# Graph network with two attention streams: the weighing on VectorE and the one-hot products on TensorE, each placed earlier in its step

## The edit

Two moves, both in `attention`, so in both layers. On TensorE the one-hot products of group p-mix go from behind the receivers' terms and part of the softmax products to the head of the step. On VectorE `weigh` goes from behind the scores and softmax work to right behind `add_windows`. No instruction is added, removed or resized, and no semaphore condition is altered.

```diff
--- before.py
+++ after.py
@@ -1430,6 +1430,15 @@
                     eng.matmul(aw_ps, g.ones_row[:, :], aw[:, 0:HD], start=True, stop=True).then_inc(aw_ok, 1)
 
                 def step(p):
+                    if (t := p.group(mix)) is not None:
+                        eng.wait_ge(msg_ok, t.n + 1)
+                        eng.wait_ge(hot_ok, t.n + 1)
+                        if (before := p.group(mix + 1)) is not None:
+                            eng.wait_ge(added, adds_through(before))
+                        for k in range(GT):
+                            ins = eng.matmul(win[:, P * k:P * k + P], msg[:, P * k:P * k + P], hot[t.pair][:, P * k:P * k + P],
+                                             start=True, stop=True)
+                        ins.then_inc(win_ok, 1)
                     if layer == 2 and (t := p.group(1)) is not None:
                         block0 = load_ints(nc, PE, g.block0, t.n, NB - 1)
                         eng.wait_ge(hotT_ok, 2 * t.n + 2)
@@ -1467,15 +1476,6 @@
 
                         eng.wait_ge(soft_ok, SOFT_OPS * k.c + 17)
                         eng.matmul(ends, hsel[:, :], spread[:, :, :].rearrange("s a q -> s (a q)"), start=True, stop=True).then_inc(ends_ps, 1)
-                    if (t := p.group(mix)) is not None:
-                        eng.wait_ge(msg_ok, t.n + 1)
-                        eng.wait_ge(hot_ok, t.n + 1)
-                        if (before := p.group(mix + 1)) is not None:
-                            eng.wait_ge(added, adds_through(before))
-                        for k in range(GT):
-                            ins = eng.matmul(win[:, P * k:P * k + P], msg[:, P * k:P * k + P], hot[t.pair][:, P * k:P * k + P],
-                                             start=True, stop=True)
-                        ins.then_inc(win_ok, 1)
                     if (k := p.chunk(soft)) is not None:
 
                         eng.wait_ge(soft_ok, SOFT_OPS * k.c + 3)
@@ -1681,6 +1681,7 @@
 
                 def step(p):
                     add_windows(p)
+                    weigh(p)
                     if layer == 2:
                         edge_scores(p)
                     else:
@@ -1692,7 +1693,6 @@
                         run_sum(k)
                     if (k := p.chunk(soft + 3)) is not None:
                         share(k)
-                    weigh(p)
                     places(p)
                     if (k := p.chunk(soft)) is not None:
                         run_max(k)
```

## What the kernel has to compute

```python
# layer 2: scores from node tables
e = leaky_relu(e_src[src] + e_dst[dst])
alpha = segment_softmax(e, dst)            # maximum with 0, sum + EPS
out = segment_sum(alpha[..., None] * h[src], dst)
# layer 3: scores from sender, receiver and edge features
e_att = nodes[senders] @ Ws + bs + edges @ We + be
recv = nodes[receivers] @ Wr + br
logits = mish(e_att + recv) @ attn_w + attn_b
w = segment_softmax(logits, receivers)
out = segment_sum(w * e_att, receivers)
```

## Where the time went without the edit

| what | us |
|---|---|
| median of 3 executions | 6146.63 (6140.89 to 6158.04) |
| the profiled execution | 6151.53 |
| its span | 6149.7 |
| VectorE busy | 4103.9 (67%) |
| TensorE busy | 4215.2 (69%) |
| GpSimd busy | 3942.3 (64%) |
| ScalarE busy | 2916.0 (47%) |

### Its profile

One profiled execution on the slowest core, in us unless ns is written; L12 is line 12 of the kernel. 1 busy time (PEld: TensorE's weight loads), 2 busy tenths in 40 slices (PEclk: granted clock), 3 DMA queues, 4 the chain that ended last, 5 costly groups with the idle time before them and its releaser, 6 DMA issues. The chain is left out here.

```text
span 6149.7 us, 89108 instructions
## 1 busy us (share of the span) xinstructions
PE 4215.2 (69%) x22663; PEld 3451.4 (56%) x22664; DVE 4103.9 (67%) x7351; ACT 2916.0 (47%) x4702; POOL 3942.3 (64%) x3442
## 2 busy tenths in 40 slices
PE   5146666665688888888837489988844777777762
PEld 4123333334566666666625489988834676776651
DVE  9369999995455555555534156555555788888875
ACT  0068888882244444444411033333321676777761
POOL 0367777774388888888840777777704766666633
PEclk5578999896688888888855555556566888888875
DMA  0186666763255555555533233333302433333321
GB/s 10 23 247 216 215 215 215 219 215 97 78 92 92 92 93 96 92 92 95 92 68 84 74 85 85 86 90 86 76 15 77 130 112 108 110 109 109 110 57 42
DMA packets 562705, 660.62 MB, mean 107 GB/s; under 512 B 132735, under 2 KB 411296, under 8 KB 562336
## 3 DMA queue, kind: packets, MB, share of 16 engines
q1 hardware_dynamic: 325090, 394.91, 20.9%
q0 software_dynamic: 197568, 223.52, 19.9%
q10 hardware_dynamic: 39776, 38.80, 2.1%
HBM read 519.55 MB, written 137.37 MB: 107 GB/s over the span
## 5 line engine op out<-in xcount | busy, mean ns | idle before, releaser
L1195 POOL DMA_INDIRECT sums<-fs_total_b,fs_to_b x392 | 617.7, 1576 | 119.9 <-issue 97.6
L1195 POOL DMA_INDIRECT sums<-fs_total_a,fs_to_a x392 | 612.2, 1562 | 119.6 <-issue 92.7
L1377 POOL DMA_INDIRECT at_V<-table,at_idx_a x392 | 411.8, 1051 | 200.6 <-issue 109.1
L1538 DVE TENSOR_TENSOR acc<-acc,psA 128x128 f32 x784 | 226.3, 289 | 467.9 <-PE psA L1476 448.5
L467 POOL DMA_INDIRECT G_a<-in_x,idx_a x392 | 406.4, 1037 | 203.9 <-issue 129.4
L1377 POOL DMA_INDIRECT at_V<-table,at_idx_b x392 | 407.3, 1039 | 200.2 <-issue 141.9
L467 POOL DMA_INDIRECT G_b<-in_x,idx_b x392 | 414.5, 1057 | 123.7 <-issue 123.7
L1377 POOL DMA_INDIRECT at_V<-table_heads,at_idx_a x392 | 386.3, 986 | 119.4 <-issue 118.8
L1377 POOL DMA_INDIRECT at_V<-table_heads,at_idx_b x392 | 384.6, 981 | 119.4 <-issue 117.3
L1476 PE MATMUL psA<-at_hot_a,at_msg 128*128 128x128 f32 x1568 | 335.6, 401 | 164.0 <-DVE at_msg L1583 163.6
L1155 DVE TENSOR_TENSOR fs_away<-fs_away,fs_first 128x8 f32<-128x8 f32 x98 | 16.4, 167 | 604.4 <-DMA sums<-fs_total_a,fs_to_a 302.6
(11 more groups left out here) (436 smaller groups left out, 12406.1 us busy)
## 6 DMA issues: line engine op xcount, KB each, us to landing
dist_a<-in_ew SPq DMA_DIRECT2D x49, 512.0 KB
dist_b<-in_ew SPq DMA_DIRECT2D x49, 512.0 KB
ef_a<-in_ef SPq DMA_DIRECT2D x49, 512.0 KB
ef_b<-in_ef SPq DMA_DIRECT2D x49, 512.0 KB
rows<-rows_sb_a SPq DMA_DIRECT2D x49, 512.0 KB
rows<-rows_sb_b SPq DMA_DIRECT2D x49, 512.0 KB
fs_row_a<-in_src SPq DMA_DIRECT2D x49, 512.0 KB
fs_row_b<-in_src SPq DMA_DIRECT2D x49, 512.0 KB
```

The lines of the kernel that those rows point to most:

```text
L1195: pool.indirect_dma_start(d["sums"][k % NA], bass.IndirectOffsetOnAxis(ap=to[t.slot][:, k:k + 1], axis=0), total[t.slot][:, P * k:P * k + ...
L1377: pool.indirect_dma_start(V[t.slot][:, k * W:(k + 1) * W], None, table, bass.IndirectOffsetOnAxis(ap=idx[t.pair][:, k:k + 1], axis=0)).the ...
L1538: eng.tensor_tensor(sums[:, cols], sums[:, cols], win[:, P * k:P * k + P], ALU.add).then_inc(added, 1)
```

## Expected

Gathers were taken to bound layer 2 (gain 0); in layer 3, VectorE's 10.8 us, GpSimd's 11.0 and some stalls made an 11.5 us step. Saving 1.35 us x about 85 groups, 6147 - 115 = 6030 us, range 5965 to 6115.

## Timing with the edit

The kernel now needs 1.9% more time.

The changed kernel took 6263.86 us (6257.21 to 6272.18, 4 executions) against 6151.18 us before: a ratio of 1.0188, 95% interval 1.0169 to 1.0207. It is slower by 1.9%. The span of its profiled execution is 6265.2 us.

A forecast was written before the change was run, and what follows sets the result against it.

The forecast's parts named there:

- Layer 2 is bound by the gathers, so the reordering is worth 0 there: Third stage's attention: GpSimd's gathers set the pace at 10.3 us a group; reordering VectorE and TensorE removes none, gain 0.
- In layer 3 the scores cover the one-hot products: Fourth stage's attention: with weighing right behind the additions, VectorE's scores' work covers TensorE's one-hot products, 3.2 us each.
- the 1.35 us of the forecast: Layer 3: time saved a group, x about 85 of 98 groups, 115 us in all.
- 11.5: Layer 3: forecast step in us, from VectorE's 10.8, GpSimd's 11.0 and some stalls in chunk steps; 12.86 before.
- GpSimd's waits for a weighing, 73 us: Layer 3: GpSimd's 73 us of waits, which the forecast put on the message buffer, were to shrink.
- The way to lose that the forecast named: Late ScalarE one-hot rows delay TensorE's other products: 0.5 us more on each of 98 groups, 6195 us; slower overall 0.09.

## Looking back

### Why the prediction was wrong

**The main cause.** The change made the kernel 113 us slower because on TensorE the small products of the softmax went behind the one-hot products and the receivers' terms, at a moment when VectorE has little else to do. In layer 2 VectorE waits for three of them (the transposed scores, the carried maxima, the ends of the sums) in every chunk of seven groups, 8.1, 7.2 and 8.0 us, 23 us a chunk where it had been 1 us; they were 162.7 us of idle time in a stretch of 600 us. With those three products put ahead of the receivers' terms, and nothing else altered, the kernel took 6126.0 us instead of 6263.9 us, and layer 2 went from 84.8 us a chunk back to 73.3 us, at 72.1 us before. The clock is not the reason: TensorE's was granted at 0.55 of full speed in that run's layer 2 and at 0.56 in the changed kernel's.

**"Layer 2 is bound by the gathers, so the reordering is worth 0 there" failed.** The pace of before was read rightly: eight gathers take 10.3 us, and a group took 10.3 us. But it was a bound from below. VectorE was busy for only 43 us of the 72 us of a chunk, and that was taken for slack that a reordering can't spend. It can: the three steps with softmax work in a chunk, which took 10.4 to 12.7 us on average from weighing to weighing, now take 15.6 to 17.7 us, and GpSimd's ring of 14 slots lets it run only two groups ahead of the weighing, which comes twelve groups behind the gather. The ring took up part of it, and then GpSimd waited: 60 us for weighed rows in 600 us, against 0.9 us before. The 134 us of layer 2 are the whole loss and more. The question not asked was which small products stand behind the moved one; the diff moves the one-hot products ahead of them, and their users on VectorE wait inside the same step.

Both engines took their work in the order of their lists. On TensorE the transposes of the scores, 0.63 us of work, started at 3920.43 us, only behind the last of the terms begun at 3916.82 us, though the scores that they read were written by 3913.95 us. The Trainium skill has this rule: in "TensorE: Matmul & The Clock Gate", section "Step-by-step: what each phase is for", it says that only weight loads are pulled ahead, while the matmuls stay in program order. The trace agrees. On VectorE no addition of the next step was run in the 5.9 us of idle time before 3921.17 us, though its one-hot products ended at 3917.0 us. The Trainium skill, in "PSUM — Partial Sum Buffer", section "Engine vs sequencer instructions", calls VectorE's queue strict first in, first out. The trace agrees there too.

**"In layer 3 the scores cover the one-hot products" was right, but not the gain from it.** The additions' 97.7 us of waiting for one-hot products in 900 us went to none in the changed kernel, and to 42.7 us in 850 us with VectorE's move alone. With that move alone the kernel took 6074.1 us, 77 us less than before, and layer 3 80 us less: 0.8 us a group, not the 1.35 us of the forecast. The seven-step chunk came to 83.6 us, 11.9 us a step, not 11.5: VectorE was busy 10.7 us of it, so the stalls come to 1.2 us a step, about half of them this remaining wait, and had been put too low. The forecast also said that GpSimd's waits for a weighing, 73 us, would shrink: 73.0 us was those before the gathers of the even groups alone, 125.8 us with the odd ones, and they are waits for a slot of the ring, not for the message buffer. With VectorE's move alone they fell to 31.1 us in 850 us. TensorE's move, added to it, took 66 us of layer 3 back. In the changed kernel VectorE waits 25.2 + 18.7 + 14.7 + 11.6 = 70.2 us for the softmax products in 900 us of layer 3, so a chunk takes 88.7 us against 89.5. The waits are shorter than in layer 2, 1.7 to 2.6 us each, since four operations of 1.2 us on the scores run between the weighing and the softmax work.

**The way to lose that the forecast named was not the one.** It named ScalarE's one-hot rows, late at the head of TensorE's step, with 6195 us. They are late at times (49.7 us of TensorE's waits in 600 us of layer 2, 106.9 us in 900 us of layer 3), but with the rows made one step earlier the changed kernel still took 6245.5 us, 18 us less. Their lateness is partly itself an effect: ScalarE can start them only behind the softmax's exponentials, which wait for VectorE's delayed shift. In one chunk the exponentials began at 3936.9 us after 9.0 us of idle time, the rows behind them at 3937.8 us, and TensorE's next one-hot products waited 7.1 us for the rows, until 3941.6 us.

**What TensorE's move needs.** Alone, without VectorE's early weighing, it costs 807 us (6958.5 us): the head of TensorE's step then waits for the end of VectorE's, and VectorE's next step for products further down in TensorE's. Between the two orders that keep VectorE's move and put the terms first, softmax products ahead of one-hot products took 6074.1 us, and behind them 6113.9 us. In the second, layer 2 lost 60 us and layer 3 won 16 us. A different order for each layer was not tried.

### What to carry to other kernels

On an engine that works through its list in order, moving a block up moves everything it passes down. List the passed instructions, and for each ask who waits for it within the same step, and how much work that engine has until then; a product of 0.6 us behind 7 to 9 us of others cost its user 7 to 8 us each time. A stage that keeps pace with a bound on another engine is safe only while each of its own steps stays within what the buffers between them can absorb, and a low busy share doesn't show that margin.

### What the runs showed that was not expected

One block at the head of TensorE's step instead of further down, with no instruction added, moved the time from 6151 us to 6958 us where it ran without its partner on VectorE, and from 6074 us to 6264 us with it. With both moves TensorE's busy share even fell, from 91% before to 78%, in 600 us of layer 2: the loss is order, not load.

The granted clock of TensorE changed inside a chunk in ways that its mean hides. Before, from 3913 to 3934 us, it stayed at 0.50 of full speed with TensorE busy all the time, and the 32 records of the receivers' terms took 6.85 us. In the changed kernel it was 0.93 from 3917 to 3921 us, and 32 records took 3.76 us; from 3921 to 3927 us, with TensorE mostly idle, it was 0.50. Over 600 us of layer 2 the means are nearly the same, 0.59 and 0.56. What sets the level was not tested.
